# Attention of a four-layer graph network: row sums by a picking matrix on four column tiles, inverted as 16 rows of 64, and new loop orders

## The diff under test

The row sums of the first 15 graphs are no longer made by eight matmuls that load 128 columns of acc and multiply them with one column of ones. A picking matrix of 32 columns, of which column 8c is one and the rest zero, is loaded instead, and 64 columns of acc move past it; this is done 16 times, on four column tiles of TensorE, so that p_z holds the 1,024 sums in 16 rows (every eighth partition) of 64. VectorE inverts all 128 partitions by 64 columns, and the 16 rows go to memory as they are: the turn on TensorE and the copy out of PSUM are gone. The picking matrix is set up by GpSimd. The last graph keeps its sums. The orders of VectorE, ScalarE and GpSimd are written anew; TensorE's sums stay between products 4 and 5 of a graph, in the loop. In the diff the orders of the first graphs on ScalarE and VectorE are cut.

```diff
@@ -768,6 +768,8 @@
     FIRST_EARLY = 4
     CENTRED = KD + 1
     TILES = B * T
+    ZG, ZC = 4, 4
+    ZN = N // (ZG * ZC)
     with ExitStack() as ctx:
         sb = lambda name, shape, dt: ctx.enter_context(nc.sbuf_tensor(name, shape, dt))
         ps = lambda name, shape, dt: ctx.enter_context(nc.psum_tensor(name, shape, dt))
@@ -783,7 +785,8 @@
         pth = sb("c_pth", [P, 2, N], F16)
         ptl = sb("c_ptl", [P, 2, N], F16)
         acc = sb("c_acc", [P, 2, N], F32)
-        rinv, rinv_rows = sb("c_rinv", [P, T], F32), sb("c_rinv_rows", [T, P], F32)
+        rinv, rinv_rows = sb("c_rinv", [P, T], F32), sb("c_rinv_rows", [P, ZN], F32)
+        pick = sb("c_pick", [P, ZC, 32], F32)
         rinv_all = sb("c_rinv_all", [P, N], F32)
         us = [sb(f"c_us{q}", [P, KD, N], F32) for q in range(2)]
         u_of = lambda b: early["own"][b] if b < OWN else us[b % 2]
@@ -797,7 +800,6 @@
         p_u = ps("c_p_u", [P, KD, N], F32)
         p_e = first_logits["p_e"]
         p_z = ps("c_p_z", [P, 512], F32)
-        p_zt = ps("c_p_zt", [P, 512], F32)
 
         const_loaded = sem("c_const_loaded")
         e_placed, relu_done, y_done = (first_logits[n] for n in ("e_placed", "relu_done", "y_done"))
@@ -805,7 +807,7 @@
         acc_done, mask_done = sem("c_acc_done"), sem("c_mask_done")
         pth_done, ptl_done = sem("c_pth_done"), sem("c_ptl_done")
         pv_done, u_first, u_taken = sem("c_pv_done"), sem("c_u_first"), sem("c_u_taken")
-        sum_done, rinv_done, rinv_turned, rows_ready = (sem(f"c_{n}") for n in ("sum_done", "rinv_done", "rinv_turned", "rows_ready"))
+        sum_done, rinv_done, rows_ready, pick_zero, pick_ready = (sem(f"c_{n}") for n in ("sum_done", "rinv_done", "rows_ready", "pick_zero", "pick_ready"))
         rows_stored, rinv_loaded = sem("c_rows_stored"), sem("c_rinv_loaded")
         last_spread, last_taken = sem("c_last_spread"), sem("c_last_taken")
         norm_done, st3_done, centre_done, square_done = (sem(f"c_{n}") for n in ("norm_done", "st3_done", "centre_done", "square_done"))
@@ -829,7 +831,7 @@
             def spread_inverse(b):
 
                 e.wait_ge(rows_ready, b + 1)
-                e.dma_start(z_dram[b], rinv_rows[:]).then_inc(rows_stored, 16)
+                e.dma_start(z_dram[b].rearrange("t n -> (t n)").rearrange("(a n) -> a n", n=ZN), rinv_rows[0:P:8, :]).then_inc(rows_stored, 16)
                 e.wait_ge(rows_stored, 16 * (b + 1))
                 after(e, norm_done, KD * b)
                 e.dma_start(rinv_all[:], z_dram[b].rearrange("t n -> (t n)").partition_broadcast(P)).then_inc(rinv_loaded, 16)
@@ -874,11 +876,19 @@
                 if here(b):
                     add_prob(e, b, t)
 
+            e.memset(pick[:], 1.0).then_inc(pick_zero, 1)
+            e.wait_ge(pick_zero, 1)
+            for c in range(ZC):
+                others = pick[:, c, :].rearrange("p (c r) -> p r c", c=ZC)[:, 0, :]
+                e.memset(others, 0.0).then_inc(pick_zero, 1)
+            for c in range(ZC):
+                e.wait_ge(pick_zero, c + 2)
+                e.memset(pick[:, c, 8 * c:8 * c + 1], 1.0).then_inc(pick_ready, 1)
             for i in range(B + LAG):
-                add(i - 1, 1)
-                add(i - 1, 2)
-                add(i - 1, 4)
                 add(i - 1, 6)
+                add(i, 1)
+                add(i, 2)
+                add(i, 4)
                 if 2 <= i < 2 + OWN * (T - 1):
                     q, t = divmod(i - 2, T - 1)
                     e.dma_start(early["adjt"][q][:, t, :], adj_t[q, t * P:(t + 1) * P, :]).then_inc(early_adjt, 16)
@@ -920,23 +930,26 @@
                 if not here(b):
                     return
                 e.wait_ge(acc_done, (b + 1) * (T - 1))
-                after(e, rinv_done, b)
+                after(e, rows_ready, b)
+                if b < B - 1:
+                    e.wait_ge(pick_ready, ZC)
+                    for c in range(ZC):
+                        for j in range(ZG):
+                            i0 = (j * ZC + c) * ZN
+                            mm = e.matmul(p_z[32 * j:32 * j + 32, 0:ZN], pick[:, c, :], acc[:, b % 2, i0:i0 + ZN],
+                                          start=(c == 0), stop=(c == ZC - 1), skip_group_check=True, tile_position=(0, 32 * j))
+                    mm.then_inc(sum_done, 1)
+                    return
                 for k in range(T):
                     mm = e.matmul(p_z[:, k:k + 1], acc[:, b % 2, k * P:(k + 1) * P], ones[:, 0:1], start=True, stop=True)
                 mm.then_inc(sum_done, 1)
 
-            def turn_inverse(b):
-                if not here(b):
-                    return
-                e.wait_ge(rinv_done, b + 1)
-                if b == B - 1:
-                    e.wait_ge(y_done, TILES)
-                    for k in range(T):
-                        mm = e.matmul(p_e[:, k * P:(k + 1) * P], rinv[:, k:k + 1].to_broadcast([P, P]), ident[:], start=True, stop=True)
-                    mm.then_inc(last_spread, 1)
-                    return
-                after(e, rows_ready, b)
-                e.transpose(p_zt[0:T, 0:P], rinv[:], ident[:]).then_inc(rinv_turned, 1)
+            def spread_last():
+                e.wait_ge(rinv_done, 1)
+                e.wait_ge(y_done, TILES)
+                for k in range(T):
+                    mm = e.matmul(p_e[:, k * P:(k + 1) * P], rinv[:, k:k + 1].to_broadcast([P, P]), ident[:], start=True, stop=True)
+                mm.then_inc(last_spread, 1)
 
             products(0, 0)
             products(0, 1)
@@ -944,30 +957,35 @@
             products(0, 3)
             products(0, 4)
             products(0, 5)
+            products(0, 6)
             sums(0)
-            products(0, 6)
             products(0, 7)
-            turn_inverse(0)
             products(1, 0)
             products(1, 1)
             products(1, 2)
             products(1, 3)
             products(1, 4)
+            products(1, 5)
             sums(1)
-            products(1, 5)
-            turn_inverse(1)
             products(1, 6)
-            for i in range(2, B + LAG):
-                products(i - 1, 7)
-                products(i, 0)
-                products(i, 1)
-                products(i, 2)
-                products(i, 3)
-                products(i, 4)
-                sums(i)
-                products(i, 5)
-                turn_inverse(i)
-                products(i, 6)
+            products(1, 7)
+            products(2, 0)
+            products(2, 1)
+            products(2, 2)
+            products(2, 3)
+            products(2, 4)
+            for i in range(4, B + LAG):
+                sums(i - 2)
+                products(i - 2, 5)
+                products(i - 2, 6)
+                if i - 2 == B - 1:
+                    spread_last()
+                products(i - 2, 7)
+                products(i - 1, 0)
+                products(i - 1, 1)
+                products(i - 1, 2)
+                products(i - 1, 3)
+                products(i - 1, 4)
 
         @block.scalar
         def _(e):
@@ -1042,65 +1060,88 @@
...
-            for i in range(4, B + LAG):
...
+            for i in range(5, B + LAG):
                 exp(i - 2, 3)
                 take(i - 3, 0)
-                high(i - 2, 1)
                 take(i - 3, 1)
-                squares(i - 4, 0)
+                relu(i - 2, 6)
                 exp(i - 2, 4)
-                relu(i - 2, 6)
                 relu(i - 2, 7)
                 exp(i - 2, 5)
+                squares(i - 4, 0)
+                relu(i - 1, 0)
                 exp(i - 2, 6)
                 place_e(i - 1)
-                relu(i - 1, 0)
                 relu(i - 1, 1)
                 exp(i - 2, 7)
+                relu(i - 1, 2)
                 exp(i - 1, 0)
-                relu(i - 1, 2)
+                exp(i - 1, 1)
                 relu(i - 1, 3)
-                exp(i - 1, 1)
                 relu(i - 1, 4)
                 squares(i - 4, 1)
                 exp(i - 1, 2)
                 relu(i - 1, 5)
+                high(i - 1, 1)
 
         @block.vector
         def _(e):
@@ -1143,15 +1184,11 @@
                 if not here(b):
                     return
                 e.wait_ge(sum_done, b + 1)
-                after(e, rinv_turned, b)
-                e.reciprocal(rinv[:], p_z[:, 0:T]).then_inc(rinv_done, 1)
-
-            def inverse_rows(b):
-                if not 0 <= b < B - 1:
-                    return
-                e.wait_ge(rinv_turned, b + 1)
-                after(e, rows_stored, 16 * b)
-                e.tensor_copy(rinv_rows[:], p_zt[0:T, 0:P]).then_inc(rows_ready, 1)
+                if b < B - 1:
+                    after(e, rows_stored, 16 * b)
+                    e.reciprocal(rinv_rows[:], p_z[:, 0:ZN]).then_inc(rows_ready, 1)
+                else:
+                    e.reciprocal(rinv[:], p_z[:, 0:T]).then_inc(rinv_done, 1)
 
             def norm(b, o):
                 if not here(b):
```

(145 more changed lines are left out.)

## The program it belongs to

```python
def _L0_gnn_ref(h, adj, W, a1, a2, g1, b1, g2, b2, g3, b3):
    Wh = jnp.einsum('bnf,of->bno', h, W)
    ei = Wh @ a1
    ej = Wh @ a2
    att = ei[:, :, None] + ej[:, None, :]
    att = _bn(att, g1, b1)
    att = jnp.where(att >= 0, att, ALPHA * att)
    att = _bn(att, g2, b2)
    att = jax.nn.softmax(att, axis=2)
    att = att * adj
    h_prime = jnp.einsum('bij,bjo->bio', att, Wh)
    h_prime = _bn(h_prime, g3, b3)
    return jax.nn.elu(h_prime)
...
h = jnp.maximum(_layernorm(x, axis=-1), 0.0)
x = x + _L0_gnn_ref(h, adj, ...)
# three more layers with the same adj follow
```

## Baseline

| quantity | value |
|---|---|
| measured times | 982.42, 1018.1, 978.61 us; median 982.42 us |
| profiled execution | 982.69 us; span of its slowest core 980.9 us |
| spans of the 8 cores | 967.6 to 980.9 us |
| mean granted TensorE clock, by core | 0.932 to 0.943 |
| TensorE matmul busy | 886.4 us (90%), 5775 instructions |
| VectorE busy | 800.0 us (82%), 1231 instructions |
| ScalarE busy | 677.3 us (69%) |
| GpSimd busy | 257.9 us (26%) |
| attention stage (first mask 246.55 us, last row sums 709.5 us) | about 463 us of the span |

### Its profile

How to read it: one execution, slowest core, us unless ns; L and a number is a source line. 1 busy time by engine, 2 the same in 40 slices (tenths; PEclk the granted TensorE clock), 3 DMA queues, 4 the chain that set the end, 5 groups by cost and what they waited for, 6 DMA issues and landing times. The chain is left out here.

```text
span 980.9 us, 15134 instructions; the slowest of 8 cores (967.6 to 980.9 us)
## 1 busy us (share of the span) xinstructions
PE 886.4 (90%) x5775; PEld 547.7 (56%) x5775; DVE 800.0 (82%) x1231; ACT 677.3 (69%) x806; POOL 257.9 (26%) x135
## 2 busy tenths in 40 slices
PE   2999995683898999999999999999968999999998
PEld 2798894562344444444444444444434655776787
DVE  4777765998978999999879999999849856768852
ACT  3899991894957789888788888888643443363640
POOL 1222210000442433333342324343311030342420
PEclk9999997555899999999999999999988999999999
DMA  8488832568566797886887768667312001213001
GB/s 235 146 255 265 273 138 93 173 158 231 151 149 206 245 256 220 251 236 208 256 257 232 248 209 276 216 235 235 98 35 85 22 1 45 86 43 109 1 23 65
DMA packets 59369, 163.48 MB, mean 167 GB/s; under 512 B 5288, under 2 KB 28448, under 8 KB 55200
## 3 DMA queue, kind: packets, MB, share of 16 engines
q1 hardware_dynamic: 56704, 158.31, 51.4%
q0 software_dynamic: 2592, 4.20, 2.7%
HBM read 147.61 MB, written 19.07 MB: 170 GB/s over the span
## 5 line engine op out<-in xcount | busy, mean ns | idle before, releaser
L912 PE MATMUL c_p_u<-c_masked,wh 128*128 128x512 f32 x904 | 403.7, 603 | 6.0 <-DVE c_masked L1126 6.0
L912 PEld LDWEIGHTS c_p_u<-c_masked,wh 128*128 128x128 f32 x904 | 171.7, 193 | 211.3 <-issue 198.5
L999 ACT ACTIVATE c_prob<-c_y,exp_bias,bend_sign 128x1024 f32<-128x1024 f32 x128 | 155.5, 1235 | 59.8 <-DVE c_y L1113 43.8
L1126 DVE TENSOR_TENSOR c_masked<-c_prob,adjr 128x1024 f32<-128x1024 f32 x128 | 173.6, 1381 | 12.2 <-issue 7.7
L869 POOL TENSOR_TENSOR c_acc<-c_acc,c_prob 128x1024 f32<-128x1024 f32 x48 | 118.8, 2474 | 222.5 <-DVE c_acc L869 177.4
L1113 DVE SCALAR_TENSOR_TENSOR c_y<-c_p_e,line_scale,c_y 128x1024 f32<-128x1024 f32 x127 | 156.9, 1273 | 1.9 <-ACT c_y L981 1.3
L981 ACT ACTIVATE c_y<-eb,relu_bias,relu_scale 128x1024 f32<-128x1024 f32 x125 | 149.5, 1233 | 1.0
L285 PE MATMUL a_pw<-a_wt_hi,a_hth 128*128 128x256 f16 x256 | 70.9, 277 | 5.0 <-ACT a_wh L248 2.6
L232 ACT ACTIVATE a_h<-a_xin,a_shift,a_rstd 128x256 f32<-128x256 f32 x128 | 66.1, 599 | 12.1 <-DVE a_shift L179 12.1
L285 PE MATMUL a_pw<-a_wt_hi,a_htl 128*128 128x256 f16 x256 | 71.0, 277 | 0.0
L285 PE MATMUL a_pw<-a_wt_lo,a_hth 128*128 128x256 f16 x256 | 71.0, 277 | 0.0
(11 more groups left out here) (391 smaller groups left out, 1629.4 us busy)
## 6 DMA issues: line engine op xcount, KB each, us to landing
adjr<-in_adj_t SPq DMA_DIRECT2D x128, 512.0 KB, 6.7
a_xin<-in_x SPq DMA_DIRECT2D x16, 1024.0 KB, 9.2
wh_dram<-a_wh SPq DMA_DIRECT2D x16, 1024.0 KB, 10.3
wh<-wh_dram SPq DMA_DIRECT2D x16, 1024.0 KB, 8.1
b_tb<-tau_dram SPq DMA_DIRECT2D x16, 512.0 KB, 4.4
eb<-e_dram SPq DMA_DIRECT2D x16, 512.0 KB, 7.9
adjr<-in_adj SPq DMA_DIRECT2D x16, 512.0 KB, 3.8
c_rinv_all<-z_dram SPq DMA_DIRECT2D x15, 512.0 KB, 5.4
```

Of the source, the lines that this page charges most:

```text
L912: mm = e.matmul(p_u[:, o, half(h)], w, p, start=(t == 0 and n < 2), stop=(t == T - 1 and n >= len(terms) - 2), skip_group_check=True)
L999: e.activation(prob[:, g % PR, :], y[:, g % YR, :], ACT.Exp, bias=shift[:, t, b:b + 1], scale=sg[:, t:t + 1]).then_inc(exp_done, 1)
L1126: e.tensor_tensor(masked[:, g % MR, :], prob[:, g % PR, :], adjr[:, g % ADJ, :], ALU.mult).then_inc(mask_done, 1)
```

## Timing with the edit

The edit saved 1.8% of the run time.

The changed kernel takes 962.69 us (median of 6 runs, 959.51 to 964.54) against 981.67 us for the kernel before (median of 6 runs). Two of those six, 1018.1 and 1032.45 us, fell in a slower state in which some cores get a lower clock, and the ratio leaves such runs out: it is 0.982 with a 95% interval of 0.9803 to 0.9838, 1.8% faster. The median of the other four is 980.27 us, so the gain is 17.6 us.

A forecast was written before the change was run, and what follows sets the result against it. TensorE was taken to bound the attention stage, with VectorE a close second that has hidden slack. From 982.4 us, 9 us for TensorE's shorter path and 3 us for the new orders gave about 971 us, range 957 to 986 us.

The forecast's parts named there:

- What sets the pace: Attention stage: TensorE, busy 30.00 of 30 us, sets the pace; a shorter TensorE path can shorten the graph's period.
- The price of the new sums: Added on TensorE per graph: 32 pairs at an estimated 0.05 us each, 0.9 to 1.9 us in all.
- The overlap: New sums on TensorE: pairs cost less than 0.05 us where the four column tiles overlap.
- The price of what went away: Removed from TensorE in each of 15 graphs: old sums, 1.84 us, and the turn, 0.27 us at most.
- VectorE has more slack than its 29.49 of 30 us tell: Attention stage: part of VectorE's busy time is no work; about 2 us a graph are lost beside GpSimd additions.
- about even: VectorE's work: it loses a copy and gains a longer reciprocal, with about no net change.
- The orders: New engine orders give back say 3 us of TensorE's 14.4 us idle before the sums, in 8 graphs.
- The way to the other side: New sums: 32 pairs without overlap at 0.115 us, orders return nothing, about 1006 us; slower by over 2%: chance 0.06.
- TensorE's part: Attention stage: shorter TensorE path saves 0.2 to 1.2 us a graph, 3 to 18 us in all, taken as 9.

## Afterwards

### Why the prediction was right, and where its sum was off

The prediction was 971 us with a range of 957 to 986 us, and it named TensorE's shorter path as the reason; the time came to 962.69 us. Point by point:

- **What sets the pace.** It was said that TensorE bounds the attention stage and that a shorter TensorE path shortens the period, the time from one graph's row sums to the next. This is shown: TensorE is busy for 30.00 of 30 us in an undisturbed window before and after, its hold by the sums (from their start to the next product's) fell by 1.12 us and the graph's period by the same 1.12 us, from 28.52 to 27.40 us; with the picking matmuls forced onto one column tile hold and period both rose by 1.32 us. Fifteen graphs at 1.12 us make 16.8 of the 17.6 us gained. This is the main cause of the outcome: the row sums hold TensorE for 0.58 us a graph and no longer 1.70 us. With the new sums alone, in the orders of before, the kernel took 961.39 us beside 982.24 us, all of the gain.
- **The price of the new sums: the step that failed.** They were estimated at 0.9 to 1.9 us a graph, from 0.05 us a pair of load and matmul, so that a gain of 9 us was put in the sum where the traces show 17. The pairs take 0.02 us each. A load of 32 columns takes 110 ns (87 ns for 8 columns, 192 ns for 128) and one matmul 219 ns, so neither alone explains it; the pace comes from four column tiles working at once. On one tile the same 32 pairs held TensorE for 1.90 us, 0.06 us each, the upper end of the estimate. The overlap was named, but as something that might take a part off, down to 0.9 us; it is worth a factor of 3.3 (1.90 to 0.58 us). The Trainium skill, page "TensorEngine Tiling (Array Packing)", section "Theoretical Speedup", gives up to 4 times for a side of at most 32; by that rule the 1.90 us of one tile would become 0.48 us at best, an estimate, and the measured 0.58 us, 3.3 times less, stays within it.
- **The price of what went away.** The old sums were taken at 1.84 us, the time that their records cover, and the turn (TensorE's transpose of the inverses) at up to 0.27 us: 2.11 us a graph. From the old sums' start to the next product's it is 1.70 us. The going of the turn is worth 0.09 us: the 32 product records behind the sums take 13.93 us with the turn among them (567.03 to 580.96 us in the trace before) and 13.84 us without it (547.89 to 561.73 us after). As much is lost in front of the tiled sums, where 24 product records take 10.39 us up to the sums instead of 10.30 us. So 1.70 us went and not 2.11; this error hid a part of the larger one on the new sums.
- **VectorE has more slack than its 29.49 of 30 us tell.** This held, and more strongly than it was argued. With the new sums in the old orders VectorE showed 29.90 of 30 us and the period was 27.40 us all the same. A mask that started beside a GpSimd addition lasted 3.22 us in the kernel before and ended 1.08 us after the addition did (570.55 and 569.47 us). The median mask takes 1.2 us. The Trainium skill, page "SBUF — State Buffer", section "Who interferes with whom", says that a VectorE instruction with two SBUF inputs contends with a GpSimd instruction that reads SBUF, for a port pair that is an exclusive lock. The trace agrees, with those 3.22 us of a mask (two SBUF inputs) and with an addition of 2.35 us on GpSimd that became 3.45 us when a mask ran beside its start. The reciprocal's growth from 0.21 to 0.56 us, against a copy of 0.27 us saved, was rightly taken as about even.
- **The orders.** They were credited with 3 us, from 14.4 us that TensorE was said to stand idle for the last addition in 8 graphs. That was a misreading: the 14.4 us add the idle time in front of matmuls and in front of weight loads, and the matmuls alone stopped for 5.5 us, in 4 graphs. The orders gave none of it back: the matmuls' stops are 0.9 to 5.5 us on the eight cores before and 2.4 to 7.2 us after, and with the orders changed alone the kernel took 987.95 us beside 982.24 us (ratio 1.0055, 1.0033 to 1.0077). With the orders alone VectorE's busy time does fall, from 29.39 to 27.54 us in a window of 30 us, most of it in the masks (mean 1447 to 1268 ns between 337 and 457 us), but that is off the path.
- **The way to the other side** (pairs of 0.115 us that do not overlap, 1006 us) did not come: even without any overlap the pairs took 0.06 us and the kernel 978.38 us.

So direction and pace held, and the sizes did not: the sum took off 12 us where 17.6 were measured. TensorE's part was 9 us and came to 16.8, chiefly because the overlap of the column tiles was undersized; the orders' part was 3 us and came to nothing. That the forecast came as near as 8 us is partly luck, as these errors point opposite ways.

A wait costs more than its own length when TensorE's clock falls behind it. In the kernel before, behind a stop of 1.28 us at 474.57 us, the eight product records after the sums took 5.21 us (476.38 to 481.59 us) and not 3.52 us (567.03 to 570.55 us), with a granted clock of 0.50 from 478 to 480 us; a stop of 1.32 us in the changed kernel was followed by no fall. The one irregular stretch of some three graphs that both kernels show in the middle of the stage on the core profiled adds 6.6 us before and 6.8 us after to the regular periods: 2.7 us of stops and 3.4 us of slower products before, 4.8 us of stops and 1.9 us of slower sums and products after.

What stays open: why the new orders make TensorE wait longer for the last addition, and what starts that irregular stretch. Neither was tried.

### What to carry to other kernels

Where TensorE sets the pace, price a small matmul by how long it keeps the next one from starting, not by its own duration, and ask first whether several of them can sit on different column tiles. A busy share near 100% of a second engine is no bound in itself: look whether single instructions in it last several times their usual duration, as such held time gave way here when the first engine got faster. Read a wait from the matmuls alone: counted with the weight loads it came to 14.4 us here where TensorE had stopped for 5.5 us. And when a change joins new work with new orders, try the two apart: here one was all of the gain and the other none.

### What the runs showed of the hardware

- 32 pairs of load (128 x 32, float32) and matmul (64 columns) on four column tiles hold TensorE for 0.58 us, and for 1.90 us on one column tile: a factor of 3.3, although the contraction still runs over all 128 rows.
- The loads take part in it: the union of the 32 loads is 0.49 us on four tiles and 1.81 us on one, at 110 ns each.
- A reciprocal in VectorE takes 0.56 us for 64 elements a partition and 0.21 us for 8, that is 6 ns for each further element; an addition or a mask of 1,024 elements takes 1.2 us, 1.2 ns an element.
- TensorE's clock can fall to its lower level, 1.2 GHz, behind a short stop: after matmuls had stopped for 6.65 us the 16 pairs of the old sums held TensorE for 3.43 us and not 1.70 us, at a granted clock of 0.50.
- A VectorE instruction that overlaps a GpSimd addition can be held until behind its end: a mask took 3.22 us instead of 1.2 us and a normalisation 2.19 us instead of 1.2 us, and the trace counts the held time as busy.
